# Inner rows of a mixture of experts: four experts at a time in four shared PSUM banks, with new sequences of the lanes

## The diff under test

The inner rows of four experts are now computed in one step into the four banks of `core` (16 matmuls) instead of four steps into `own[u]`. A semaphore tells ScalarE after every two experts, and ScalarE takes two experts (1024 columns) with one Relu. The first four experts go to `pT[u]`, the second four to `sx[u]`, and both groups of inner rows come before the first outer products. TensorE's steps per batch in this block go from fourteen to eight, ScalarE's from eleven to seven. The outer products wait for `h_ready` after each pair of experts; they still go to `own[u]`. The sequences of lanes in `ORDER` of all engines are replaced throughout, the first layer's part too.

```diff
--- before.py
+++ after.py
@@ -62,75 +62,73 @@
 ORDER = {
     "gpsimd":
-        "121303201122003311111022200123102033133211200112330422001223100331132311200220023210031331323221"
...
+        "223010132200113320220022003133111021330202410102232123003112331210202332200110303211233112033002"
...
     "tensor":
-        "412120303121201033011012113121031030302130213202112120112111411423230102203201120313203120210233"
...
-        "030330000",
+        "423201302120201120203220230212001320031021321330132023210310203120230230102102201012301313002123"
...
+        "212112222",
...
@@ -320,6 +318,7 @@
         squares = [t[:, 512:768] for t in pT]
         hidden = [t[:, 1024:1536] for t in pT]
         FOUR = EXPERTS // 2
+        expert_hidden = [pT, sx]
         ctx_sq = [t[:, 1536:1664] for t in pT]
         bits = [t[0:CODE, 0:128] for t in qk]
         syndrome = [t[0:DATA, 128:256] for t in qk]
@@ -678,22 +677,26 @@
                 nc.tensor.matmul(own[u][:, :], xnT[u][:, :], field(weight)[:, b * 512:b * 512 + 512],
                                  start=True, stop=True).then_inc(h_psum[u], 1)
 
-            def mlp_hidden(self, u, e):
-
-                self.wait(gate_taken[u] if e == 0 else y_taken[u] if e == FOUR else h_ready[u])
-                for c in range(4):
-                    a = (e * 4 + c) * 128
-                    last = nc.tensor.matmul(plane(own[u], c), field("L3_ffn_W1")[:, a:a + 128], xnT[u][:, :],
-                                            start=True, stop=True)
-                last.then_inc(h_psum[u], 1)
-
-            def mlp_out(self, u, part):
-                self.wait(h_ready[u])
+            def mlp_hidden(self, u, part):
+
+                self.take_core(h_ready[u], 2 * part + 2)
                 for i in range(FOUR):
                     for c in range(4):
                         a = ((part * FOUR + i) * 4 + c) * 128
-                        last = nc.tensor.matmul(plane(own[u], i), plane(pT[u], i * 4 + c), field("L3_ffn_W2")[:, a:a + 128],
-                                                start=(c == 0), stop=(c == 3))
+                        last = nc.tensor.matmul(plane(bank(i), c), field("L3_ffn_W1")[:, a:a + 128], xnT[u][:, :],
+                                                start=True, stop=True)
+                    if i % 2:
+                        last.then_inc(h_psum[u], 1)
+
+            def mlp_out(self, u, part):
+                self.wait(gate_taken[u] if part == 0 else y_taken[u])
+                for i in range(FOUR):
+                    if i % 2 == 0:
+                        self.wait(h_ready[u])
+                    for c in range(4):
+                        a = ((part * FOUR + i) * 4 + c) * 128
+                        last = nc.tensor.matmul(plane(own[u], i), plane(expert_hidden[part][u], i * 4 + c),
+                                                field("L3_ffn_W2")[:, a:a + 128], start=(c == 0), stop=(c == 3))
                 last.then_inc(y_psum[u], 1)
 
             def single_keys_values(self, u):
@@ -842,8 +845,8 @@
                 yield self.norm_transpose(u)
                 yield self.router(u, "L3_ffn_W_router")
                 for part in range(2):
-                    for e in range(part * FOUR, part * FOUR + FOUR):
-                        yield self.mlp_hidden(u, e)
+                    yield self.mlp_hidden(u, part)
+                for part in range(2):
                     yield self.mlp_out(u, part)
                 yield self.gate_transpose(u)
                 yield self.gate_bias(u, "L3_ffn_b2")
@@ -1244,8 +1247,8 @@
                 yield from self.norm_stats(u, one=True)
                 yield from self.gates_start(u, "L3_ffn_b_router")
                 yield from self.gates_finish(u, True)
-                self.seen.next(h_ready[u], EXPERTS)
-                self.seen.next(h_psum[u], EXPERTS)
+                self.seen.next(h_ready[u], FOUR)
+                self.seen.next(h_psum[u], FOUR)
                 for part in range(2):
                     yield from self.mlp_out(u, part)
                 yield self.last_result(u)
@@ -1339,10 +1342,10 @@
                 nc.scalar.activation(gate[u][:, 48:56], gate[u][:, 8:16], ACT.Exp, bias=gate[u][:, 24:25])\
                     .then_inc(gate_exp[u], 1)
 
-            def mlp_hidden(self, u, e):
+            def mlp_hidden(self, u, part, half):
                 self.wait(h_psum[u])
-                at = e % FOUR * 512
-                nc.scalar.activation(pT[u][:, at:at + 512], own[u][:, :], ACT.Relu).then_inc(h_ready[u], 1)
+                at = slice(half * HALF, half * HALF + HALF)
+                nc.scalar.activation(expert_hidden[part][u][:, at], core[:, at], ACT.Relu).then_inc(h_ready[u], 1)
 
             def unit_squares(self, u):
                 self.wait(proj_psum[u])
@@ -1482,8 +1485,9 @@
             def mlp_mixture(self, u):
                 yield self.norm(u)
                 yield self.gates(u)
-                for e in range(EXPERTS):
-                    yield self.mlp_hidden(u, e)
+                for part in range(2):
+                    for half in range(2):
+                        yield self.mlp_hidden(u, part, half)
                 yield self.take_gates(u)
 
             def batch(self, u, i):
```

More of the change, by code:

```diff
@@ L64 @@
     "gpsimd":
-        "121303201122003311111022200123102033133211200112330422001223100331132311200220023210031331323221"
-        "010332023133012012231130312210021231311203013220102311230301021312203011211322033100122312102331"
-        "020233213300211203013320113202031102101232331021231002231031020233213302011203013302112023032110"
-        "3021233103202031302121003321320203010233230003030",
+        "223010132200113320220022003133111021330202410102232123003112331210202332200110303211233112033002"
@@ L69 @@
+        "211310032311202331003121233002211003323210321002310231031230132210032313202113003132222003131233"
+        "202011320323101023232011301233012302103310221100221330021133202021103201031320301221310310023310"
+        "2120310133100121023033312102031013321013201321212",
     "sync":
-        "444444444444444444441111222233330000121111302222333300001211113222203333000012111132222033330000"
-        "1230",
+        "444444444444444444442222000011113333203122220000333311112302222133330000111120312222000033331111"
@@ L72 @@
+        "0312",
     "tensor":
-        "412120303121201033011012113121031030302130213202112120112111411423230102203201120313203120210233"
[L74 to L87, removed]
@@ L88 @@
-        "132103032012210220032200223223032003213213312321301333032100130231030130303033030032032103020231"
-        "031201232320012030210302122010210202012031013213111230203203203302322030030303303003030303030303"
-        "030330000",
-    "vector":
[L92 to L119, removed]
@@ L120 @@
-    "scalar":
[L121 to L133, removed]
@@ new lines @@
+        "423201302120201120203220230212001320031021321330132023210310203120230230102102201012301313002123"
+        "141410230123340123014323121230402102210313201320312202312042302142013010231420132103230123032131"
+        "021303223012320132021201320310202130120321031203232132001230211312013312032103203112020102213021"
+        "012012301232020130102103132013201322130230031301132012311031131303032130300323123132210112121302"
+        "300320213322023203023122101210301002011320320302321230021330323020320302303210113013023213010313"
@@ new lines @@
+        "110313031332121323231212210320132102001021302210300102200202030322233132103201320013213021321010"
+        "203102331203013203201132333223123123023103202312103011303123021021332101323012031323210313013011"
+        "301231013000132312231232311022223222021032103223012320230231022302132031232332131202303303023203"
+        "030331003013110123120013023120123023212012031201310222121021210323221233121332131322231213202303"
+        "301230131020301201203213302321320320303320303220331312000303102313021301031203120123012302131130"
@@ new lines @@
+        "131031023301001120102201312030120132121202121020213200110121120210131232131301222202302010323301"
+        "221303023130312103033002101320003301030303200321203021112031201201321302021131013210221321213211"
+        "101202212010012021302310233021031233032100132013013233033020003102130213033021023031230132031203"
+        "101321320301201010201010301032231023113123012301321320110130130103213311013113101010301013103210"
+        "220121030100103230310320131020333032323303001033232210321301133013321031213201201311321302032113"
@@ new lines @@
+        "122121231121231110212101010123030031032130302303003030130133103321002321213123312121221211211221"
+        "212112222",
+    "vector":
+        "223230302011130124240404141424243404344044444424244441202024123202022023402040404040420424343101"
+        "044231313214303131313134034141441443424201012420203040402020210240124234444344100102242042444441"
```

(39 more changed lines are left out.)

## The program it belongs to

```python
def _L3_ffn_ref(x, W_router, b_router, W1, b1, W2, b2):
    ...
    logits = flat_x @ W_router + b_router
    top_vals, top_idx = jax.lax.top_k(logits, TOP_K)
    ...
    router_weights = jax.nn.softmax(sparse_logits, axis=-1)
    final_output = jnp.zeros_like(flat_x)
    for e in range(NUM_EXPERTS):
        expert_mask = jnp.any(top_idx == e, axis=-1)
        h = jax.nn.relu(flat_x @ W1[e] + b1[e])
        y = h @ W2[e] + b2[e]
        w = router_weights[:, e] * expert_mask.astype(x.dtype)
        final_output = final_output + y * w[:, None]
    return final_output.reshape(Bv, Sv, D)
...
x = x + _L3_ffn_ref(_layernorm(x, axis=-1), L3_ffn_W_router, ...)
```

## Baseline

| | |
|---|---|
| time, median of 3 runs | 1572.0 us (1569.65 to 1576.4) |
| time of the profiled execution | 1572.45 us |
| its span | 1570.7 us |
| TensorE matmul busy (PE) | 1253.4 us, 80% of the span |
| TensorE weight load busy (PEld, overlaps PE) | 901.3 us, 57% |
| VectorE busy (DVE) | 964.8 us, 61% |
| ScalarE busy (ACT) | 830.1 us, 53% |
| GpSimd busy (POOL) | 272.3 us, 17% |
| mean granted TensorE clock | 0.885 of full |
| chain that ended last, by engine | PE 54%, ACT 22%, DVE 17%, issue 4% |

### One profiled run, no edit

How to read it: one execution, slowest core, us unless ns; L and a number is a source line. 1 busy time by engine, 2 the same in 40 slices (tenths; PEclk the granted TensorE clock), 3 DMA queues, 4 the chain that set the end, 5 groups by cost and what they waited for, 6 DMA issues and landing times.

```text
span 1570.7 us, 30450 instructions
## 1 busy us (share of the span) xinstructions
PE 1253.4 (80%) x12264; PEld 901.3 (57%) x12264; DVE 964.8 (61%) x2947; ACT 830.1 (53%) x1563; POOL 272.3 (17%) x399
## 2 busy tenths in 40 slices
PE   4788889877757878977878779878797899777868
PEld 2455555555546556844666567556564676554757
DVE  7975555656754755557675665665766655667632
ACT  1236655543466584336564764364648542746752
POOL 4122321201111211111121211111212111211110
PEclk9979999988778979988989889889899998887979
DMA  7200310052200002020410111103102020220000
GB/s 256 95 1 1 129 61 2 2 134 68 68 1 3 1 3 68 5 68 1 110 28 1 41 30 38 34 5 95 39 2 68 3 70 3 68 68 1 1 4 4
DMA packets 75126, 66.04 MB, mean 42 GB/s; under 512 B 3429, under 2 KB 71141, under 8 KB 74729
## 3 DMA queue, kind: packets, MB, share of 16 engines
q1 hardware_dynamic: 74410, 64.07, 14.4%
q10 hardware_dynamic: 576, 0.03, 0.0%
HBM read 37.84 MB, written 26.21 MB: 41 GB/s over the span
## 4 chain that ended last, share of the span: by engine, by line
PE 54%; ACT 22%; DVE 17%; issue 4%; DMA 1%; POOL 1%; SPq 1%; DVEq 0%; ACTq 0%
PE own L686 7%; PE own L695 6%; PE own L557 5%; PE core L505 5%; DVE nmax L936 5%; PE core L538 5%; ACT sx L1309 4%; PE own L678 2%; DVE x_all L1049 2%; ACT L1509 2%; PE core L518 2%; PE core L533 2%; PE core L484 2%; ACT pT L1345 2%; PE own L441 2%
## 5 line engine op out<-in xcount | busy, mean ns | idle before, releaser
L1539 POOL TENSOR_TENSOR rs<-mv,minus_half 128x1 f32<-128x1 f32 x192 | 111.1, 582 | 892.6 <-DVE mv L888 892.4
L1309 ACT ACTIVATE sx<-core 128x1024 f32<-128x1024 f32 x160 | 157.5, 1023 | 174.0 <-PE core L538 129.6
L1049 DVE SCALAR_TENSOR_TENSOR x_all<-own,gate,x_all 128x128 f32<-128x128 f32 x384 | 130.5, 347 | 111.3 <-PE own L695 80.6
L936 DVE TENSOR_REDUCE nmax<-core 128x16 f32<-128x2048 f32 x64 | 146.5, 2288 | 43.4 <-PE core L505 43.0
L686 PE MATMUL own<-xnT,later 128*128 128x128 f32 x1024 | 154.3, 299 | 23.2 <-ACT pT L1345 16.7
L557 PE MATMUL own<-sx,v 128*32 128x128 f32 x3072 | 128.5, 300 | 43.1 <-ACT sx L1309 39.5
L686 PEld LDWEIGHTS own<-xnT,later 128*128 128x128 f32 x1024 | 135.4, 206 | 46.0 <-ACT pT L1345 27.1
L1345 ACT ACTIVATE pT<-own 128x512 f32<-128x512 f32 x128 | 76.4, 598 | 112.7 <-PE own L686 112.7
L557 PEld LDWEIGHTS own<-sx,v 128*32 128x32 f32 x3072 | 82.8, 117 | 83.6 <-ACT sx L1309 53.3
L695 PE MATMUL own<-later,pT 128*128 128x128 f32 x1024 | 125.3, 281 | 4.3 <-ACT pT L1345 4.1
L505 PE MATMUL core<-kX,qk 32*128 32x256 f32 x1280 | 106.2, 450 | 28.2 <-issue 14.6
(11 more groups left out here) (270 smaller groups left out, 2472.4 us busy)
## 6 DMA issues: line engine op xcount, KB each, us to landing
sx<-shift SPq DMA_DIRECT2D x64, 256.0 KB, 4.2
shift<-sx SPq DMA_DIRECT2D x32, 384.0 KB, 4.4
shift<-pT SPq DMA_DIRECT2D x32, 384.0 KB, 4.6
later<-in_butterfly SPq DMA_DIRECT2D x18, 512.0 KB, 4.8
later<-in_later SPq DMA_DIRECT2D x1, 7207.5 KB
first<-in_first SPq DMA_DIRECT2D x1, 1069.0 KB, 5.7
out<-x_all SPq DMA_DIRECT2D x16, 64.0 KB, 1.5
later<-in_wide SPq DMA_DIRECT2D x1, 512.0 KB, 4.6
```

The source lines that it names most:

```text
L936: nc.vector.tensor_reduce(spare_columns(nmax[u]), core[:, :].rearrange("q (g p j k) -> q g p j k", g=4, p=PLANES, j=2), AX, ALU.max, negat ...
L1049: return nc.vector.scalar_tensor_tensor(out=self.x[u], in0=y, scalar=gate[u][:, e:e + 1], in1=self.x[u], op0=ALU.mult, op1=ALU.add)
L1309: nc.scalar.activation(halves_of(sx[u])[:, half], halves_of(core)[:, half], ACT.Exp, scale=HSCALE)\
L1539: nc.gpsimd.tensor_tensor(rs[u][:, 1:2], mv[u][:, 1:2], minus_half[:, :], ALU.pow).then_inc(rstd_ready[u], 1)
```

## A guess before measuring

TensorE, busy 80% of the span, was taken to bound the eight-expert stage. From 1572 us, 18 us of recovered waiting came off and 8 us of collisions were added: 1562 us, range 1535 to 1592.

## Measured

Run time went up by 0.55%.

The changed kernel takes 1582.2 us (median of 15 runs, 1565.6 to 1593.7) against 1571.2 us before (15 runs, 1565.6 to 1578.0). The ratio is 1.0055, with a 95% interval of 1.0031 to 1.0079: slower by about half a per cent. The medians take all 15 runs; the ratio leaves out the changed kernel's three slow ones, 1589.2 to 1593.7 us, so the distance is 11 us by the medians and 9 us by the ratio.

What follows compares the result with a forecast made beforehand.

Steps and rivals of the forecast that it cites:

- the largest term of the sum: Stage with the eight experts: about 18 us of waiting for Relus expected back, taken off 1572 us.
- Recovered waits: Inner rows waited 16.7 us for the previous Relu, outer ones 4.1 us; about 18 of these 21 us expected back.
- Matrix work taken as unchanged: Eight experts on TensorE: 1024 inner and 1024 outer multiplications stay at 154.3 and 125.3 us.
- Collisions of 8 us: Shared banks: 32 groups hold them 5.8 us each, 186 us in all, against other lanes' attention; charged 8 us.
- The new order: New order of all engines from the first layer on: adds an uncertainty of its own in both directions, no size given.
- The Relus: ScalarE: four Relus of 1024 columns per batch replace eight of 512; 65 us busy instead of 76.4, worth little alone.
- The way to the other side: Shared banks: 32 holds cost 1.3 us each on average, 42 us against 18 recovered, giving 1596 us; slower had chance 0.30.

## Looking back

### Why the prediction was wrong

The forecast was 1562 us, 0.6% faster, with a chance of 0.30 for slower; measured were 1582 us, 0.55% slower by the ratio, inside the range of 1535 to 1592 us and on the other side.

**The main cause.** The change did not make TensorE wait longer (311 us after, 317 us before); it made more of its work run at half clock, 314 instead of 268 us, which costs 23 us, more than the 6 us of waiting and 10.5 us of work that it saved (the work counted as if all at full clock). The granted clock fell from 0.885 to 0.875. That this is what separates the two kernels was shown by dead multiplications put into TensorE's waits, which add work and can help only through the clock: with them the changed kernel took 1555.6 us at a clock of 0.919 and the kernel before 1562.8 us at 0.921. So at nearly equal clock the change is ahead by 7 us (the intervals of the two ratios overlap slightly), and without them it is behind by 9 to 11 us; the clock's term between the two kernels shrank from 23 to 6 us, while the other two together went from 17 to 14 us. The same dead work at steps that did not wait made the changed kernel slower, 1622.4 us.

**The failed step: the sum had no term for the clock.** It took 18 us of recovered waiting less 8 us of collisions off the time, as if a microsecond of TensorE's work cost the same wherever it lay. The profile before showed digits from 7 to 9 in its row of the granted clock and 0.885 in the mean. The mean lies 0.115 below full, at two levels of full and half, so 23% of the span, some 360 us, ran at half clock. A tenth more of that is already worth up to 18 us, as much as the largest term of the sum. Half-clock time had to be a term with a range of its own; measured, it was 34 us more of half clock, 46 us more of work in it, and 23 us of time. Without it the traces show 17 us saved, where the forecast had 10.

**Recovered waits: right in kind.** Inner and outer rows waited 21 us for Relus before; after, 7 us are left (5.2 and 1.8 us), so 14 us came back where 18 were expected. Not foreseen was the wait of the two small steps that end a mixture, 37.7 us before and 9.3 us after. That is the work of the new sequences and not of the groups: with the new structure on the old sequences they still wait 37.6 us.

**Matrix work taken as unchanged: missed.** The count of multiplications is the same, but the inner rows keep TensorE busy for 136.3 instead of 154.3 us, as the records of a large group overlap more. These 18 us are as much as the largest term of the sum. Over the whole kernel 10.5 us less work are left, counted as if at full clock. The forecast also priced a group as 16 records of 0.299 us, 4.8 us. The trace has 32 overlapping records for a group and 4.3 us (136.3 / 32); that 4.8 came near is luck.

**Collisions of 8 us: right for what can be read directly, short in what follows.** Groups waited 5.2 us for attention's readers of the shared banks and attention 2.6 us for the groups' Relus, 8 us together. Beyond these, waits moved to other steps: 14 us more before the transposes of the maxima, 14 us before those of the normed rows, 11 us before the shifted scores (13.4 before, 24.6 after). With the new structure on the old sequences these three grew by 6, 4 and 4.5 us only, so more than half of it comes with the new sequences. The net saving of waiting is 6 us, not 10; that the two lie so near is luck, as several larger terms of either sign stand behind it.

**The new order: an uncertainty without a size.** The new structure on the old sequences, with the groups placed by a rough model, took 1631.6 us, 59 us more than before, 40 of waiting and 25 of half clock by its trace, less 4 of other work. The new sequences brought some 50 us of it back. A better placement on the old sequences may exist, so both figures may be too large.

**The Relus: right.** 64 Relus of 1024 columns at 1.02 us each were expected, and the trace has them:

```profile
L1348 ACT ACTIVATE pT<-core x32: 1002/1024/1026, 509.8 to 1553.2; 128x1024 f32<-128x1024 f32 x32
```

These are the first four experts of each batch; the 32 Relus of the second four, to `sx`, have the same median of 1024 ns. ScalarE is busy 822.7 instead of 830.1 us, 7 us less where 11 were expected. The forecast took that as worth little by itself, and no run tests it alone.

**The way to the other side** was named as collisions, 1596 us, outside the forecast's own range. The direction came true and the mechanism not: waiting did not grow but fell by 6 us, and what is left over is the clock. Only with the groups on the old sequences did waiting grow by about what that path charged for collisions, 40 us beside 42.

What stays open: why the new layout of the waits drops the clock more often, in 44 stretches instead of 39. The number of the waits does not tell it: TensorE has 157 waits above 0.6 us before, 230 us in all, and 162 after, 224 us in all. Half-clock work is as much with the groups on the old sequences (318 us, clock 0.873), so it is not a property of the new sequences alone; which of the holding of the banks and the loss of small steps between other lanes' steps does it, was not separated, and the old structure on sequences newly made for it was not run.

### What to carry to other kernels

Where TensorE is the busiest engine and its granted clock moves up and down within the run (39 and 44 stretches at half clock here), a schedule is not judged by its waiting alone: count the work at half clock in the trace too, since nearly equal waiting (317 and 311 us here) came with 134 and 157 us lost at half clock. A cheap test of it is dead multiplications in the longest waits: if the time falls, the clock is the lever, and if the work can be moved into these gaps instead, so much the better. And where fixed sequences are built around a structure, a change of structure is to be priced with its loss on the old sequences (at most 59 us here) and the part of the new ones (some 50 us) apart.

### What the runs showed of the hardware that was not expected

- Dead work made both kernels faster: 223 f32 multiplications of 128 x 128 (some 56 us at full clock) took 24 to 27 us off the changed kernel, 213 took 10 us off the kernel before, at granted clocks of 0.919 and 0.921 for 0.875 and 0.885.
- One example of the changed kernel: a wait of 1.60 us, 1.15 us of scores, then a wait of 3.41 us, at whose start the record has the clock fall to half; it stayed at 0.50 for the 13.6 us after that wait, although TensorE was busy 9.46 us of these.
- The same program took from 1565.6 us (clock 0.889) to 1587.5 us (clock 0.874); the kernel before spread over 1565.6 to 1578.0 us. The page "TensorE: Matmul & The Clock Gate" (section "What's actually happening") of the Trainium skill calls the gate's window "free-running", so that the point of transition varies from run to run. The spreads are in line with that, but no run here separates it from other causes.
